# Batch 0's preparation: order of q's write, place of its splits, and place of the last down additions

### What does this kernel compute?

```python
x = x + 0.5 * ffn(layernorm(x))
x = x + attn(layernorm(x))          # causal, 16 query heads, 4 key heads of 16 channels, rotated
x = x + 0.5 * ffn(layernorm(x))
# ffn(x): w_down @ (silu(w_gate @ x) * (w_up @ x)), hidden 704; the weights are integers with scales
# attn(x): q, k, v = x@Wq, x@Wk, x@Wv; q, k = rope(q), rope(k)
#          softmax(q k^T / 4, causal) @ v, then @ Wproj
```

### What does the change do?

q's write of tile 1 is issued ahead of the keys' read. The steps at which k's low part, q's rotation and q's splits are placed move ahead, and the two halves of `add_down` for batch 3 move from ahead of attention to behind the row maxima of units (0, 2) and (0, 5). The arithmetic is the same.

```diff
-FIRST_HIGH_AT = [(3, 0), (3, 2)]
-FIRST_MIDDLE_AT = [(3, 1), (3, 3)]
-FIRST_KV_AT = [(2, 4), (2, 5), (2, 5), (3, 0), (3, 1)]
-FIRST_Q_AT = [(3, 1), (3, 1), (3, 1), (3, 2), (3, 3)]
+FIRST_HIGH_AT = [(3, 0), (3, 0)]
+FIRST_MIDDLE_AT = [(3, 1), (3, 1)]
+FIRST_KV_AT = [(2, 4), (2, 5), (2, 5), (3, 0), (3, 0)]
+FIRST_Q_AT = [(2, 5), (2, 5), (2, 5), (3, 1), (3, 2)]
+LAST_DOWN_AT = [(0, 2), (0, 5)]
...
             write(0, KV_TILE)
+            write(0, Q_TILE)
             read_k(0)
-            write(0, Q_TILE)
             read_q(0, 0)
...
                         if present("s", b):
                             row_max(b, slot, i)
+                        if b == 0 and (slot, i) in LAST_DOWN_AT:
+                            add_down(0, B - 1, LAST_DOWN_AT.index((slot, i)))
...
-                for p in range(2):
-                    add_down(0, B - 1, p)
                 for b in range(B + 1):
                     iteration(b)
```

### Where does the old version spend its time?

The page is one execution under the profiler, slowest core; times in us unless marked ns, Lnnn a source line. Parts: engine busy times, 40 slices in busy tenths (PEclk is TensorE's granted clock), DMA queues, the critical chain, the costliest instruction groups (busy, mean ns, idle before and its releaser), DMA issues. The chain is left out here.

```text
span 422.8 us, 6818 instructions
## 1 busy us (share of the span) xinstructions
PE 352.8 (83%) x2372; PEld 237.8 (56%) x2387; DVE 293.4 (69%) x586; ACT 213.7 (51%) x379; POOL 201.8 (48%) x240
## 2 busy tenths in 40 slices
PE   1696899999286888899888998899987499999992
PEld 1685777888253534554544555445532387777782
DVE  3967698878679767798587985988721245868643
ACT  2452435556123655577545765566574236363550
POOL 6124655578805882567705776132222035444451
PEclk9998999999778888999999999999999889999997
DMA  8900000023641434235222444021000000101011
GB/s 250 278 2 4 2 0 1 2 50 102 201 141 45 131 100 133 66 115 159 78 78 65 133 145 128 26 47 33 4 1 2 2 2 1 51 1 50 1 51 50
DMA packets 24308, 28.80 MB, mean 68 GB/s; under 512 B 5072, under 2 KB 20432, under 8 KB 24272
## 3 DMA queue, kind: packets, MB, share of 16 engines
q1 hardware_dynamic: 24272, 28.33, 22.5%
HBM read 13.44 MB, written 11.53 MB: 59 GB/s over the span
## 5 line engine op out<-in xcount | busy, mean ns | idle before, releaser
L935 DVE TENSOR_REDUCE mneg<-bank 128x1 f32<-128x384 f32 (+3 forms) x176 | 106.3, 635 | 36.5 <-PE bank L621 33.6
L1151 ACT ACTIVATE pT<-bank 128x512 f32<-128x512 f32 x160 | 90.3, 595 | 45.6 <-PE bank L645 45.0
L1269 POOL TENSOR_TENSOR hl<-hf,hh 128x512 fp32r<-128x512 f32 (+1 forms) x48 | 64.8, 1352 | 85.7 <-ACT hh L1090 85.7
L414 PE MATMUL bank<-xh,guh 128*128 128x512 f32 x176 | 72.3, 411 | 10.4 <-issue 8.5
L616 PE MATMUL bank<-kst,qst 96*128 96x128 bf16 (+3 forms) x256 | 65.3, 314 | 13.7 <-DMA qst<-expand 7.2
L1317 POOL TENSOR_SCALAR_AFFINE_SELECT pT<-pT 128x512 f32<-128x512 f32 x64 | 39.6, 635 | 75.8 <-ACT pT L1151 75.7
L416 PE MATMUL bank<-xl,guh 128*128 128x512 f32 x176 | 70.7, 402 | 0.0
L645 PE MATMUL bank<-qst,kst 99*128 99x512 bf16 (+3 forms) x256 | 62.1, 307 | 8.2 <-ACT pT L1151 4.2
L814 DVE SCALAR_TENSOR_TENSOR hf<-bank,s_gu,sg 128x512 f32<-128x512 f32 (+1 forms) x48 | 35.8, 745 | 41.2 <-ACT sg L1082 21.4
L1090 ACT ACTIVATE hh<-hf 128x512 fp32r<-128x512 f32 (+1 forms) x48 | 30.3, 632 | 60.4 <-DVE hf L814 53.5
L414 PE MATMUL bank<-dh,hh 128*128 128x256 f32 (+1 forms) x192 | 51.3, 298 | 6.7 <-POOL hl L1269 6.5
(11 more groups left out here) (127 smaller groups left out, 520.7 us busy)
## 6 DMA issues: line engine op xcount, KB each, us to landing
qst<-expand SPq DMA_DIRECT2D x16, 384.0 KB, 4.3
expand<-parts SPq DMA_DIRECT2D x12, 384.0 KB, 3.0
q_swap<-q_raw SPq DMA_DIRECT2D x24, 128.0 KB, 2.4
expand<-parts SPq DMA_DIRECT2D x12, 256.0 KB, 3.1
out_dram<-X SPq DMA_DIRECT2D x4, 512.0 KB, 3.2
X<-L_attn_x_dram SPq DMA_DIRECT2D x1, 1536.0 KB, 8.7
expand<-parts SPq DMA_DIRECT2D x12, 128.0 KB, 3.2
kst<-expand SPq DMA_DIRECT2D x4, 384.0 KB, 3.8
```

Of the source, the lines that this page charges most:

```text
L414: pe.matmul(acc, ah, bh, start=start, stop=False, skip_group_check=check)
L935: dve.tensor_reduce(mneg[:, g % 2, heads[0]:heads[-1] + 1, j], acc[:, 0:keys * len(heads)].rearrange("p (a k) -> p a k", k=keys), AX.X, AL ...
L1151: act.activation(pT[:, g % 2, i, :], p_bank[w % P_BANKS][:, :], ACT.Exp, scale=float(HD) ** -0.5).then_inc(exp_done, 1)
L1269: pool.tensor_tensor(hl[0:rows, i, :], hf[0:rows, i % 2, :], hh[0:rows, i, :].bitcast(F32), ALU.subtract).then_inc(hl_done, 1)
```

### What were the times without the change?

| | |
|---|---|
| median of 3 runs | 426.47 us (421.63 to 427.61) |
| profiled execution | 424.51 us, span 422.8 us |
| TensorE busy | 352.8 us (83%) |
| VectorE busy | 293.4 us (69%) |
| ScalarE busy | 213.7 us (51%) |
| GpSimd busy | 201.8 us (48%) |
| DMA, hardware queue | 22.5% of 16 engines |
| mean granted TensorE clock | 0.953 |

### Did it help?

New time over old: 1.0108, so slower.

| | before | changed |
|---|---|---|
| median | 424.44 us (13 runs, 421.52 to 427.61) | 428.64 us (13 runs, 425.31 to 430.48) |
| ratio to before | | 1.0108, 95% interval 1.0076 to 1.0139 |
| profiled execution, its span | 424.51 us, 422.8 us | 426.90 us, 425.2 us |

The change makes the kernel slower by 1.1%, where 1.6 us less was forecast. The profiled execution of the changed kernel is one of its faster ones, so its trace shows 2.4 us of the 4.2 us between the medians.

What follows compares the result with a forecast made beforehand. It took the seam before batch 0's attention, idle for lack of data until q's read, as where the change acts. Net 3.9 - 2.3 = 1.6 us, from 426.47 to 424.9 us, 80% range 420.5 to 428.0.

Steps and rivals of the forecast that it cites:

- The early start of the first scores: Seam before batch 0's attention: scores 4.5 us earlier, of which 3.9 us reaches the first row maximum and enters the sum.
- The steps moved ahead in the last feed-forward chunk: Moved ScalarE and GpSimd steps shuffle the last feed-forward chunk by a few tenths of a microsecond either way.
- The third term: Batch 3's two down additions, 3.05 us, free before, now between row maxima holding the score banks: about 2.3 us returns.
- q's read near 107 and the scores near 111.5 instead of 116.04: At the seam: k's write near 99, q's about 101, taking 5.5 us or up to a microsecond more; scores 4.5 us earlier.
- The first row maximum 3.9 us earlier, at 113.3: VectorE at attention's start: two normalizations after rstd, ready at 111.74, put it near 113.3 instead of 117.16.
- The slow side of the prediction: GpSimd's wait for k's middle part delays the feed-forward chain 2 us, additions cost all 3.05 us: about 428.
- No later large wait hides it, since attention runs dense from there.: Attention after the seam: the net gain of 1.6 us is not hidden by a later large wait.

### Why was the prediction wrong?

It forecast 424.9 us, 1.6 us less than before, with an 80% range that ended at 428.0; the change made the kernel 1.1% slower (428.64 against 424.44 us). Two terms of its sum failed. The early start of the first scores was to bring 3.9 us at the first row maximum and all of that at the end; it brings about 1. The steps moved ahead in the last feed-forward chunk (k's low part, q's rotation, q's splits) were to cost a few tenths; they cost about 3. The third term, the two additions of the down product moved between the first row maxima, was 2.3 us and measured about 2.

With the write order alone changed the kernel took 0.9977 of its time before (interval 0.9926 to 1.0027). With the order and the moved additions it took 1.0032, with the order and the moved steps 1.0059, with all three 1.0108. So, by differences of these ratios, the additions cost 0.5% (2.1 to 2.3 us) and the moved steps 0.8% (3.2 to 3.5 us). The intervals are some 0.4% wide to either side. Clear of them are that the whole is slower, that putting the moved steps back helps, and that the additions moved alone cost time.

The main cause in the traces: in batch 0's first key group TensorE starts early, then stands in short waits for VectorE, and its granted clock stays at 0.50 to about 129 us, where before it was 1.00 from about 121. With 23 useless matmuls put into those waits the clock came back at about 115 us and the kernel took 426.06 us instead of 428.64.

- **q's read near 107 and the scores near 111.5 instead of 116.04.** Right: 106.55 and 111.47. In part by luck, as two terms were off and offset each other: the writes began at 100.09 and not near 99, and q's read followed them after 6.5 us and not 8.
- **The first row maximum 3.9 us earlier, at 113.3.** It came at 114.45. The normalization in front of it waited for `rstd` until 112.93, 1.2 us later than before, since chunk 3 ended later.
- **The moved steps shuffle chunk 3 by a few tenths of a microsecond.** Failed. VectorE's rotation of q now ran beside GpSimd's rotation of k, took 5.0 us instead of 2.4, and the chunk's last down matmul came 1.2 us later. With q's moved steps put back, and only k's low part left early, it came at 109.80, as before (110.05). The slow side of the prediction, near the measured time in number (428), blamed GpSimd's wait for k's middle part; that wait was still there and did not delay the chunk's end. Yet the kernel then took 429.81 us, and 426.52 us only with k's low part put back too. So the 1.2 us are explained, and how the rest of the 3 us comes about is open.
- **The additions give back about 2.3 us.** Right in size, by the differences of the ratios. Out of the free wait they had been in, they cost more: moved alone, without the early write, they made the kernel 7.5 us slower (431.91 us, 1.0172 of before).
- **"No later large wait hides it, since attention runs dense from there."** Failed for the gain of the early start. The ring's next job after the first scores waits for normalized tiles (TensorE idle 3.10 us), and the project job of batch 1's k and v waits for both low parts of x, which VectorE makes between row maxima and additions (2.24 us). The clock stayed at 0.50 through these waits, the project job took 2.9 us instead of 1.6, and the row maximum behind it waited 3.18 us instead of 1.65. With the write order alone changed that wait is 3.17 us too, and of a lead of 2.9 us at the first row maximum 1.1 us is left behind it. Filling TensorE's waits brought the wait back to 1.65 us. Attention had slack for the loss as well: a lag of 5.4 us at the second key group was 2.3 us at the twelfth.

The lag grew once more behind the project job. VectorE's split of the first maxima, four steps of 0.17 us before, fell into GpSimd's rotation of batch 1's k, and three of the steps took 1.1 to 1.2 us. Making the rotation wait for the split took these 3 us away at 130 us, but VectorE then stood 2.85 us in the next wait for TensorE, which the kernel before has too, and at the twelfth key group nothing was left of the gain, while the filler had kept 2.1 us there. The times are less plain: the median moved from 428.64 to 428.21 us, but the ratio fell to 1.0045 (1.0001 to 1.0089), the same as with the filler (1.0000 to 1.0090), which removes this collision too. So one trace each says that the clock leads and the collision follows; how the loss divides between them is not shown by the times.

The Trainium skill, SBUF — State Buffer, section "Who interferes with whom", says that a VectorE instruction with two SBUF inputs contends with a GpSimd instruction that reads SBUF, that a copy or cast in a two-port mode excludes GpSimd for a whole instruction, and that a `tensor_reduce` never contends on this chip. The traces agree: casts and two-input steps of 0.17 us took up to 1.25 us beside GpSimd's of 1.3 us, and six row maxima took 3.27 us in the kernel before, beside GpSimd's rotation, as long as in the changed one, where the rotation was over.

The Trainium skill, TensorE: Matmul & The Clock Gate, section "What's actually happening", says that the clock follows how busy TensorE has recently been. The run with filler agrees: 10.10 us busy of 12 at a mean clock of 0.89, against 5.89 us at 0.50.

Left open: why the early low part of k alone, with a chunk that ended on time, gave 429.81 us (4 runs, interval of the ratio 1.0038 to 1.0214). Its trace left that of the kernel with all moved steps put back only behind the project job, by 0.6 us of clock and a collision. That such small differences of phase decide several microseconds is seen in this one pair of traces; a run that fixes the phase was not made. The changed kernel's trace also holds only 2.4 of the 4.2 us between the medians.

### What carries over to other kernels?

A consumer that starts earlier gains only up to its next wait, so follow the engine's program past the wait that is removed, to the first job that needs something else, and ask what the clock will be there. Work that stands in a wait for data is free; moved behind the data it has a price, here about 2 us and, with the data still late, 7 us. Before moving elementwise work of VectorE, look at what GpSimd does in the same microseconds: VectorE's three steps beside GpSimd's took 5.0 us instead of 2.4.

### What was not expected of the hardware?

- The granted clock stayed at 0.50 for some 17 us (111.9 to 128.8), although TensorE was busy for 5.89 of the first 12 us and for all of the next 5. Extra matmuls in its waits, the first eleven from 113.67, brought it back at about 115.
- Instructions on 128x16 elements, 0.17 us alone, took 1.11 to 1.25 us beside GpSimd's elementwise ones; in the changed kernel the third of four took 0.17, the three around it 1.11 to 1.21.
- The same project job of 6 float32 matmuls took 2.9 us at 0.50 and 1.6 us at 1.00, and VectorE's wait for the row maximum behind it was 3.18 and 1.65 us.
